# Graph attention on one core: the adjacency turned by a transposing DMA out of SBUF, with six of the first block's 24 units in the stage of x

**Profile.** The page is one execution under the profiler, slowest core; times in us unless marked ns, Lnnn a source line. Parts: engine busy times, 40 slices in busy tenths (PEclk is TensorE's granted clock), DMA queues, the critical chain, the costliest instruction groups (busy, mean ns, idle before and its releaser), DMA issues.

```text
span 2481.4 us, 83612 instructions
## 1 busy us (share of the span) xinstructions
PE 2372.0 (96%) x37640; PEld 2223.0 (90%) x37640; DVE 2224.9 (90%) x2086; ACT 2211.5 (89%) x2600; POOL 716.7 (29%) x688
## 2 busy tenths in 40 slices
PE   6899889999999999989999899999899999999996
PEld 3343489999999999989999899999899999999996
DVE  6376889999989999899999899999799999899996
ACT  3276889999989999989999889999799999999995
POOL 0000000000005243253342452534334435354550
PEclk9999999999999999999999999999999999999998
DMA  9789995565985656976668966568966668823221
GB/s 268 200 226 283 279 285 169 177 209 156 216 256 177 226 190 200 230 239 216 198 193 208 256 213 210 171 215 204 250 215 203 195 213 193 237 75 131 105 79 40
DMA packets 577128, 496.70 MB, mean 200 GB/s; under 512 B 356336, under 2 KB 528368, under 8 KB 558320
## 3 DMA queue, kind: packets, MB, share of 16 engines
q1 hardware_dynamic: 572320, 489.75, 68.1%
q10 hardware_dynamic: 4448, 1.57, 0.3%
HBM read 366.74 MB, written 86.77 MB: 183 GB/s over the span
## 4 chain that ended last, share of the span: by engine, by line
PE 48%; ACT 3%; DVE 3%; DMA 2%; issue 1%; SPq 1%; POOL 1%; DVEq 0%; ACTq 0%; POOLq 0%
PE ps L1140 48%; ACT shared L535 3%; DMA adj_scratch<-adj_f 1%; SPq L376 1%; DVE shared L815 1%; DVE shared L823 0%; DMA shared<-elu_scratch 0%; POOL lscale L1238 0%; DVE shared L804 0%; DVE z L856 0%; ACT adj_in L630 0%; POOL lshift L1242 0%; DVE adj_f L717 0%; POOL lt L1226 0%; DVE lstats L900 0%
## 5 line engine op out<-in xcount | busy, mean ns | idle before, releaser
L1140 PE MATMUL ps<-shared 128*128 128x130 f16 x36864 | 2111.0, 220 | 48.7 <-DVE shared L823 31.7
L1140 PEld LDWEIGHTS ps<-shared 128*128 128x128 fp8e4 x36864 | 2108.2, 98 | 52.0 <-issue 35.0
L535 ACT ACTIVATE shared<-z,n 128x1024 int8<-128x1024 f32 x912 | 960.7, 1145 | 0.0
L535 ACT ACTIVATE shared<-s1b,n 128x1024 int8<-128x1024 f32 x899 | 947.3, 1145 | 9.4 <-DMA v_scratch<-shared 9.4
L815 DVE TENSOR_TENSOR shared<-shared,adjt 128x2048 int32<-128x2048 int32 x288 | 659.2, 2289 | 76.9 <-ACT shared L535 64.7
L823 DVE TENSOR_TENSOR shared<-shared,adjt 128x2048 int32<-128x2048 int32 x288 | 658.2, 2285 | 4.2 <-PE ps L1140 3.8
L1226 POOL TENSOR_SCALAR lt<-lmv 128x1 f32<-128x1 f32 x40 | 107.7, 2691 | 1525.0 <-DVE lmv L904 1525.0
L717 DVE TENSOR_SCALAR adj_f<-adj_in 128x2048 uint8<-128x2048 int32 x144 | 175.8, 1221 | 31.3 <-DMA adj_scratch<-adj_f 31.3
L1116 PE MATMUL ps<-shared 128*128 128x512 f32 x384 | 170.5, 601 | 13.2 <-ACT shared L580 5.7
L804 DVE TENSOR_SCALAR shared<-s1b,sc 128x1024 int8<-128x1024 f32 x253 | 180.7, 750 | 0.0
L804 DVE TENSOR_SCALAR shared<-z,sc 128x1024 int8<-128x1024 f32 x240 | 171.6, 751 | 0.0
(11 more groups left out here) (108 smaller groups left out, 819.8 us busy)
## 6 DMA issues: line engine op xcount, KB each, us to landing
shared<-v_scratch SPq DMA_DIRECT2D x144, 1040.0 KB, 7.6
adj_in<-in_adj_dram SPq DMA_DIRECT2D x144, 1024.0 KB, 8.0
adj_scratch<-adj_f SPq DMA_DIRECT2D x144, 256.0 KB, 8.5
v_scratch<-z SPq DMA_DIRECT2D x12, 1040.0 KB, 6.3
z<-in_x_dram SPq DMA_DIRECT2D x48, 256.0 KB, 4.3
s1b<-negs_scratch SPq DMA_DIRECT2D x24, 512.0 KB, 6.5
z<-negs_scratch SPq DMA_DIRECT2D x24, 512.0 KB, 6.6
elu_scratch<-z SPq DMA_DIRECT2D x40, 256.0 KB, 4.7
```

Of the source, the lines that this page charges most:

```text
L535: return act.activation(cmp_i8[(n * NSEG + s) % 4][:, c // 2, c % 2], s1b[n % 2], ACT.Sign, bias=n2[:, h, s * SEG + c:s * SEG + c + 1])
L1140: return pe.matmul(ps[:, r // PER_BANK, at:at + REG], m[:, c // 2, c % 2, t * P:(t + 1) * P], V[hp][:, s * SEG + c, sg], start=first, stop ...
```

**Starting point.**

| what | value |
|---|---|
| median of 3 runs | 2485.12 us (2482.55 to 2494.04) |
| the profiled execution's own time | 2483.23 us |
| span of the profiled execution | 2481.4 us, mean granted clock 0.986 |
| TensorE busy with matmuls | 2372.0 us (96%) |
| VectorE, ScalarE busy | 2224.9 us, 2211.5 us (90%, 89%) |
| matmuls of the heads, line 1140 | 36864, 2111.0 us |
| DMA | 577128 packets, 356336 of them under 512 B; 496.70 MB |

**Task.**

```python
h = jnp.einsum('ni,hif->hnf', x, W)
s1 = jnp.einsum('hnf,hf->hn', h, a1)
s2 = jnp.einsum('hnf,hf->hn', h, a2)
scores = jax.nn.leaky_relu(s1[:, :, None] + s2[:, None, :], negative_slope=0.2)
scores = jnp.where(adj[None] > 0, scores, -9e15)
att = jax.nn.softmax(scores, axis=-1)
out = jnp.einsum('hnm,hmf->hnf', att, h)
out = jax.nn.elu(jnp.transpose(out, (1, 0, 2)).reshape(N, 512))
return layernorm(x + out)
```

**Modification.** A unit is no longer stored row by row and read back through the transposing DMA. The transposing DMA now reads `adj_f8` in SBUF itself. In the first block it writes `adjt`; for the later blocks it writes one of two staging buffers `adj_st` in SBUF, which is stored, already turned, in `adjt_scratch`, and in the last head of a block one plain transfer of 1 MB per segment takes the place of four transposing ones. A cast waits for the turn of the unit two before it, where it waited for that unit's store. In the first block six units in place of nine are cast in the stage of x, one per six tiles in place of four, and the other 18 in the stage of h, two per five tiles in place of one per three.

```diff
-        EARLY = 8
+        EARLY = 5
         def early_unit(t):
-            return (t - 11) // 4 if t >= 11 and t % 4 == 3 and (t - 11) // 4 <= EARLY else None
+            return (t - 11) // 6 if t >= 11 and t % 6 == 5 and (t - 11) // 6 <= EARLY else None
         def late_unit(t):
-            return EARLY + t // 3 if t % 3 == 2 and EARLY + t // 3 < UNITS else None
+            k = EARLY + t // 5 * 2 + t % 5 // 3
+            return k if t % 5 in (2, 4) and k < UNITS else None
...
-            def store_unit(g):
+            def turn_unit(g):
                 sp.wait_ge(adj_cast, g + 1)
-                sp.dma_start(a8_rows[g], adj_f8[:, g % 2]).then_inc(adj_stored[g % 2], 16)
-            def turn_unit(g):
-                b, k = g // UNITS, g % UNITS
-                for e in range(2):
-                    sp.wait_ge(adj_stored[e], (g + 2 - e) // 2 * 16)
-                sp.dma_start_transpose(adjt16[:, k * IB:(k + 1) * IB], a8_d[g].bitcast(U16)
-                                       ).then_inc(adjt_loaded[k // 4], 16)
+                m = g - UNITS
+                if m >= 2:
+                    sp.wait_ge(adj_stored[m % 2], m // 2 * 16)
+                to = adjt[:, g * 2 * IB:(g + 1) * 2 * IB] if m < 0 else adj_st[m % 2]
+                sp.dma_start_transpose(to.bitcast(U16).rearrange("p (t i) -> p t i", t=IBT), adj_f8[:, g % 2].rearrange("p t j -> p (t j)").bitcast(U16)
+                                       ).then_inc(adj_turned[g % 2], 16)
+            def store_unit(m):
+                g = UNITS + m
+                sp.wait_ge(adj_turned[g % 2], (g // 2 + 1) * 16)
+                sp.dma_start(adjt_d[m], adj_st[m % 2]).then_inc(adj_stored[m % 2], 16)
             def step(k):
                 load_unit(k + 2)
-                store_unit(k)
...
-                if k:
-                    turn_unit(k - 1)
+                turn_unit(k)
...
             def reload(b, s):
                 sp.wait_ge(neg_done, ((b - 1) * NH + NH - 1) * NSEG + s + 1)
-                for g in range(b * UNITS + 4 * s, b * UNITS + 4 * s + 4):
-                    turn_unit(g)
+                m = (b - 1) * UNITS + 4 * s
+                for e in range(2):
+                    sp.wait_ge(adj_stored[e], (m + 4) // 2 * 16)
+                sp.dma_start(adjt[:, s * RB:(s + 1) * RB].rearrange("p (u i) -> p u i", u=4),
+                             adjt_d[m:m + 4].rearrange("u p i -> p u i")).then_inc(adjt_loaded[s], 16)
...
-                    if b < NB - 1 and s % 2 == 0:
-                        store_unit(UNITS + UPH * n + s // 2)
+                    if s % 2 == 0 and 0 < UPH * n + s // 2 <= (NB - 1) * UNITS:
+                        store_unit(UPH * n + s // 2 - 1)
+                    if s % 2 == 0 and b < NB - 1:
+                        turn_unit(UNITS + UPH * n + s // 2)
...
                 if g >= 2:
-                    dve.wait_ge(adj_stored[g % 2], g // 2 * 16)
+                    dve.wait_ge(adj_turned[g % 2], g // 2 * 16)
```

More of the change, by code:

```diff
@@ L58, in bass_gat @@
     v_d = nc.dram_tensor("v_scratch", [NH, P, NT, 2 * REG], F16, kind="Internal").ap()
-    a8_d = nc.dram_tensor("adj8_scratch", [NB * UNITS, IB, 2 * P], U8, kind="Internal").ap()
+    adjt_d = nc.dram_tensor("adjt_scratch", [(NB - 1) * UNITS, P, 2 * IB], U8, kind="Internal").ap()
     s1_d = nc.dram_tensor("negs1_scratch", [NH * NT, P], F32, kind="Internal").ap()
@@ L95, in bass_gat @@
         adjt32 = adjt[:, :].bitcast(I32)
-        adjt16 = adjt[:, :].bitcast(U16)
         def pairs(area):
@@ L152, in bass_gat @@
         u, t1, t2, t3 = (a.rearrange("p (h t) -> p h t", h=NH) for a in (u_, t1_, t2_, t3_))
+        adj_st = [z[:, 4096 + 2048 * k:6144 + 2048 * k] for k in range(2)]
         s1b = [s1b0[:, :], zf(0, IB)]
@@ L234, in bass_gat @@
         adj_cast = sem("adj_cast")
+        adj_turned = [sem("adj_turned0"), sem("adj_turned1")]
         adj_stored = [sem("adj_stored0"), sem("adj_stored1")]
@@ L307, in bass_gat @@
         x_pairs = x.rearrange("(q p e) f -> q e p f", p=P, e=2)
-        a8_rows = a8_d.rearrange("u (t p) j -> u p t j", p=P)
         out_r = out.rearrange("(t p) f -> t p f", p=P)
@@ L366, in load_x @@
                 sp.dma_start(xs[:, t % XR], x_pairs[t // 2, t % 2]).then_inc(x_loaded[t % XR], 16)
-            def store_unit(g):
+            def turn_unit(g):
                 sp.wait_ge(adj_cast, g + 1)
-                sp.dma_start(a8_rows[g], adj_f8[:, g % 2]).then_inc(adj_stored[g % 2], 16)
-            def turn_unit(g):
-                b, k = g // UNITS, g % UNITS
-                for e in range(2):
-                    sp.wait_ge(adj_stored[e], (g + 2 - e) // 2 * 16)
-                sp.dma_start_transpose(adjt16[:, k * IB:(k + 1) * IB], a8_d[g].bitcast(U16)
-                                       ).then_inc(adjt_loaded[k // 4], 16)
+                m = g - UNITS
[8 more added lines that the diff above has]
+                sp.dma_start(adjt_d[m], adj_st[m % 2]).then_inc(adj_stored[m % 2], 16)
             def step(k):
                 load_unit(k + 2)
-                store_unit(k)
-                if k == 7:
+                if k == 6:
                     sp.wait_ge(wn_ready, 1)
-                if k == 11:
+                if k == 10:
                     sp.wait_ge(x_normed, NT)
-                if k == UNITS // 2 + 1:
+                if k == UNITS // 2:
                     sp.wait_ge(sc_ready, 4)
-                if k == O_TOP // (2 * IB) + 1:
+                if k == O_TOP // (2 * IB):
                     for e in range(2):
@@ L401, in _ @@
                     step(k)
-            step(EARLY - 1)
             sp.wait_ge(s_copied, NT // 4)
@@ L429, in _ @@
                     load_v(0, t // (2 * SEG))
-            turn_unit(UNITS - 1)
             def load_y():
@@ L812, in take_positive @@
                 dve.wait_ge(cmp_dve, q + 1)
-                if h == 0:
-                    dve.wait_ge(adjt_loaded[s], (b + 1) * 64)
+                if h == 0 and b == 0:
+                    for e in range(2):
+                        dve.wait_ge(adj_turned[e], (4 * s + 4) // 2 * 16)
+                elif h == 0:
+                    dve.wait_ge(adjt_loaded[s], b * 16)
                 dve.tensor_tensor(cmp32[q % 4], cmp32[q % 4], adjt32[:, s * SW:(s + 1) * SW], ALU.bitwise_and
```

**After the run.** Run time went down by 2.4%.

The kernel with the change takes 2428.44 us (median of 4 runs, 2427.52 to 2428.99) beside 2486.1 us before: a ratio of 0.9763, 95% interval 0.974 to 0.9787, 57.7 us less.

A forecast was written before the change was run, and what follows sets the result against it. TensorE bounds the heads; gains lie where the DMA engines are full: stages of x and h and changes of block. 11 + 6 + 18 = 35 us off 2486.1 us gave 2450 us, range 2426 to 2498 us.

The forecast's parts named there:

- The changes of block: Five changes of block lose about 35 to 40 us; plain 1 MB transfers replacing four turns each win 18 us.
- although the other traffic remains: At a change of block, the same segment should land sooner with other traffic still there; 18 us counted.
- The stage of x: Some 6 MB, about 20 us of DMA, leave this stage; TensorE idles only 4 of 20 us there; 11 us won.
- The stage of h: About as many bytes as before, in short pieces; of 17 us without a matmul, 6 us won.
- The way to the other side: First block's 24 turns out of SBUF each hold the queue 4 us more: 2515 us; slower by over 0.5%, chance 0.16.

**Why the prediction was right, and where its terms were off.**

The forecast was 2450 us, faster, with 2426 to 2498 us as the range; 2428.44 us was measured, 2.4 us above the low end. It summed three terms, 35 us; the traces show 13.5, -4.5 and 44.9 us, 54 in all. That the time is still inside the range is luck: the largest term came out at two and a half times its size, and a loss in the stage of h that was not foreseen took part of it back. With the change and the old schedule of the first block, which avoids that loss, the kernel took 2409.69 us, below the range.

**Main cause.** At each change of block the masks of the next block were read through transposing DMAs out of DRAM, 24 of 256 KB each, while the DMA engines were full. Each such read takes 0.70 us of all 16 engines longer than a plain read of the same pieces, 24 x 0.70 = 17 us per change by estimate, and the masks of the last segment, and at four of five changes the layer norm's rows queued behind them, kept VectorE waiting 6.6 to 12.1 us. The change turns the units ahead, during the heads, where the engines have room, and reads them back plainly. With the change made in the first block alone the kernel took 2466.57 us and the breaks stood; when its turning reads were then made plain ones of the same size and the same short pieces, which leaves the turn out, it took 2427.34 us, and the breaks were gone: at one change SyncE was held 48.3 us in place of 58.2 by the 24 transfers, and the rows behind them went out 14 us sooner. The Trainium skill, in "Advanced Engine Details and Errata", section "X-Bar Transpose (TRN2)", says that "TRN2 transpose DMAs are as fast as regular DMAs"; for these reads out of DRAM the 0.70 us each and the 39 us between the two runs say otherwise.

**The changes of block, counted at 18 us of some 35 to 40: measured 44.9 of 47 us.** The mechanism was named rightly (plain transfers land sooner than four turns), the size was not. The step that failed is "although the other traffic remains": it took a full DMA system after the change for a reason to keep half the loss. Over the last head of a block and the first of the next the engines are indeed nearly as full after (share 0.99 for 1.05), but they move 292 GB/s in place of 247, and no wait is left. The loss was also read a little short: of the 47 us some 37 are idle time of TensorE, and the rest is matmuls right after it; 128 of them took 8.85 us, where an unbroken run does 128 in 7.29 us, and the granted clock was 0.84 while they ran (1065.8 to 1074.6 us; a mean of its two levels, 1.2 and 2.4 GHz), after 7.41 us of idle time.

**The stage of x, 11 us: measured 13.5.** The term was right, its reason only in part. The forecast counted three loads, the stores and two turns taken out, and named 31.3 us in which VectorE waited for the stores; 25.5 us of them lie in this stage, the rest in the stage of h. Of the 13.5 us, 8.6 are idle time of TensorE, and 4.9 are matmuls that run faster (granted clock of the stage 1.00 in place of 0.94), which the forecast did not count. With nine units in that stage as before, but turned out of SBUF, the first matmul of h starts at 104.77 us, against 104.27 with six and 117.81 before. So the stage did not need fewer units; it needed the store, and the turn that waited for it, out of the way.

**The stage of h, 6 us gained: measured 4.5 us lost.** The forecast found "about as many bytes as before" in this stage, and was right: 47.4 MB after, 47.1 MB before. The step that failed is to count 6 of 17 us without a matmul as won all the same. (The stretch with these 17 us reaches 28 us into the heads; the stage itself has 13.) The DMA engines were full in this stage before and stayed so (mean share 0.95, 256 and 251 GB/s), so the same bytes took the same time and a little more. VectorE, which casts in program order and waits for the turn two units back, shows it: 29.4 us in nine waits, 9.9 us in the longest. With one unit per three tiles and nine units ahead the stage moves 43.7 MB at 256 GB/s, VectorE waits 3.8 us, the stage takes 170.9 us in place of 188.9, and the kernel takes 2409.69 us. The 3.7 MB fewer are about 14 of these 18 us at 256 GB/s, by estimate; that the rest comes from the order of casts and turns is not shown. The half of the change that moved units to the stage of h therefore costs 19 us by the medians, 13 us by the two ratios to the kernel before (0.9763 and 0.9712, whose intervals do not meet); the turn out of SBUF with its plain reload alone is worth more than the whole.

**The way to the other side** was a turn out of SBUF that holds the queue 4 us longer than one out of DRAM, which lands in 4.7 us. That figure was the median of all 144 turns, 120 of them at the changes of block; in the stages of x and h, where the 4 us were to be paid, a turn out of DRAM had landed in 8.4 us, and one out of SBUF lands in 9.0. So the price was 0.6 us, and the turn out of SBUF replaces a store and a turn that had to follow each other; in the heads it lies where the DMA engines have room. Two explanations that looked as likely fell: with the short stores put back beside the change the kernel took 2425.99 us at a DMA share of 81.6%, and with the rows merely issued ahead of the turns the old kernel took 2471.89 us, its waits having moved to the masks.

What stays open: why a turning read is slower than a plain one of the same pieces, and how the front's gain splits within the 10 to 21 us that the run with the change in the first block alone gave (its trace shows 14 us); and what part of the loss in the stage of h is order rather than bytes.

**What to carry to other kernels.**

Judge transfers by what they demand where the DMA engines are full, not by their total: here the busy share rose from 68.1% to 72.9% (and to 81.6% in one run) while the time stayed down, because the work had moved to where there was room. Do a transposition ahead, and leave only plain transfers at the point that everything waits for. Before work is moved from one stage to another, look at which of them has the DMA engines to spare: here they were full in the stage that took the three units (share 0.95) and fell to 0.12 at the end of the one that gave them up. Take the price of a transfer from the stretch where it will be paid, and not from the median of a whole kernel (4.7 us there, 8.4 us in the front). And time the parts of a combined change one by one, since one half can hide the other's cost.

**What the runs showed of the hardware.**

A transposing read of 256 KB out of DRAM took 0.70 us of all 16 DMA engines longer than a plain one in the same 256-byte pieces. Going from pieces of 256 bytes to 2 KB saved another 75 us of the engines' time (0.652 x 2426.1 less 0.622 x 2423.0) and nothing measurable in the kernel's (2427.34 and 2425.88 us). At the end of a change of block, with the engines full, issuing four transfers of 256 KB held SyncE for 8.8 to 11.6 us, plain in pieces of 256 bytes or transposing, and for 5.1 to 5.9 us in pieces of 2 KB. In the stages of x and h a transposing transfer of 256 KB landed in 9.0 us out of SBUF and in 8.4 us out of DRAM (medians).
